# Four attention layers on one core: the bias fill moved from ahead of the first score block to ahead of the sums

## What was changed

The `rel` fill of a tile goes from place 0 (after the first maximum block, ahead of the first score block) to place 5, after the last score block. At place 5 the walk of TensorE now takes the planned fills before it takes the sums of the tile before; no other fill stands at place 5.

```diff
             if t < 12 and u + 2 < UNITS:
-                plan[u][t][0].append(("rel", u + 2, t))
+                plan[u][t][SB].append(("rel", u + 2, t))
...
                     for i in range(SB + 1):
+                        for item in plan[u][t][i]:
+                            fill(item)
                         if i == SB and 0 < tile <= TILES * UNITS:
                             attend(tile - 1)
-                        for item in plan[u][t][i]:
-                            fill(item)
                         if 0 <= u < UNITS and i < SB:
                             fill(("score", tile, i))
```

## The program it belongs to

```python
x = x + layer(_gn(x))
# layer:
q, k, v = qkv[0], qkv[1], qkv[2]                      # qkv = x @ qkv_w + qkv_b
attn = einsum('bqc,bkc->bqk', q * scale, k)           # 2304 x 2304 for each head and image
rel_h = einsum('bhwc,hkc->bhwk', r_q, Rh)             # bias of the key's row, by the query
rel_w = einsum('bhwc,wkc->bhwk', r_q, Rw)             # bias of the key's column
attn = softmax(attn + rel_h[..., :, None] + rel_w[..., None, :])
out = (attn @ v) @ proj_w + proj_b
```

## The kernel as it stood

| | |
|---|---|
| median of three runs | 7361.34 us |
| the profiled execution's own time | 7353.75 us |
| its span | 7352.0 us |
| mean granted TensorE clock | 0.977 of full |
| TensorE matmul busy | 7031.3 us (96%) |
| VectorE / ScalarE busy | 5486.9 us (75%) / 4647.0 us (63%) |
| chain of work that ended last | TensorE 89%, DMA 4%, SyncE's queue 2% |
| L528 exponential of 128 x 512 / 128 x 256, mean of one | 597 ns / 404 ns |
| L761 weight load of a bias matmul, mean of one | 126 ns |

### One profiled run, no edit

How to read it: one execution, slowest core, us unless ns; L and a number is a source line. 1 busy time by engine, 2 the same in 40 slices (tenths; PEclk the granted TensorE clock), 3 DMA queues, 4 the chain that set the end, 5 groups by cost and what they waited for, 6 DMA issues and landing times.

```text
span 7352.0 us, 143490 instructions
## 1 busy us (share of the span) xinstructions
PE 7031.3 (96%) x55904; PEld 4425.8 (60%) x55904; DVE 5486.9 (75%) x10165; ACT 4647.0 (63%) x10033; POOL 931.2 (13%) x966
## 2 busy tenths in 40 slices
PE   6999999999999999999999999999999999999998
PEld 4655656556665565655656566565666656666664
DVE  5776777767777677776778778786777867777773
ACT  1666666666666666665666666666666666666665
POOL 2111101120101101011101111011111011010110
PEclk7999999999999999999999999999999999999999
DMA  5556666556665666656566656665556665666663
GB/s 140 126 138 142 134 137 142 140 139 134 137 152 133 144 131 145 143 134 146 126 144 143 145 138 135 137 147 142 136 134 138 147 144 132 135 147 144 136 135 95
DMA packets 270705, 1013.97 MB, mean 138 GB/s; under 512 B 102544, under 2 KB 155216, under 8 KB 174160
## 3 DMA queue, kind: packets, MB, share of 16 engines
q1 hardware_dynamic: 270032, 1004.79, 60.0%
HBM read 745.26 MB, written 255.69 MB: 136 GB/s over the span
## 4 chain that ended last, share of the span: by engine, by line
PE 89%; DMA 4%; SPq 2%; issue 2%; DVE 1%; ACT 1%; POOL 1%; POOLq 0%; ACTq 0%; DVEq 0%
PE work L750 29%; PE work L741 25%; PE work L815 25%; PE work L761 5%; DMA qk_scratch<-back 2%; DMA moving<-rel_scratch 2%; PE work L799 2%; PE work L780 1%; SPq L366 1%; PE work L788 1%; PE work L767 0%; DVE mpart L632 0%; ACT back L550 0%; POOL back L484 0%; ACT probs L528 0%
## 5 line engine op out<-in xcount | busy, mean ns | idle before, releaser
L632 DVE TENSOR_REDUCE mpart<-work 128x1 f32<-128x512 f32 (+1 forms) x8640 | 5082.6, 630 | 1559.1 <-PE work L750 1540.4
L528 ACT ACTIVATE probs<-work 128x512 f32<-128x512 f32 (+1 forms) x8640 | 4040.8, 558 | 900.8 <-PE work L741 882.0
L741 PE MATMUL work<-moving,keys 113*128 113x512 f32 (+1 forms) x8640 | 3439.1, 399 | 219.8 <-ACT back L550 85.9
L750 PE MATMUL work<-mkeys,hi 128*128 128x512 f32 (+1 forms) x8640 | 3470.4, 404 | 24.3 <-DVEq L647 19.4
L750 PEld LDWEIGHTS work<-mkeys,hi 128*128 128x128 f32 x8640 | 1663.7, 193 | 1154.6 <-DVE mpart L632 824.0
L741 PEld LDWEIGHTS work<-moving,keys 113*128 113x128 f32 x8640 | 1656.6, 192 | 765.7 <-ACT probs L528 191.5
L815 PE MATMUL work<-probs,vall 128*17 128x288 f32 x27648 | 2049.2, 415 | 0.0
L815 PEld LDWEIGHTS work<-probs,vall 128*17 128x17 f32 x27648 | 642.3, 97 | 803.0 <-ACT probs L528 228.8
L469 POOL TENSOR_TENSOR full<-full,hi 128x384 f32<-128x384 f32 x576 | 579.5, 1006 | 1691.0 <-DVE hi L675 1691.0
L511 ACT ACTIVATE full<-work 48x384 f32<-48x384 f32 x576 | 279.1, 485 | 733.8 <-PE work L761 733.8
L474 POOL TENSOR_TENSOR rden<-oraw,rden 128x576 f32<-128x576 f32 x96 | 136.0, 1417 | 4206.6 <-DMA rden<-inverse_scratch 4206.6
(11 more groups left out here) (42 smaller groups left out, 632.9 us busy)
## 6 DMA issues: line engine op xcount, KB each, us to landing
moving<-rel_scratch SPq DMA_DIRECT2D x1728, 144.0 KB
moving<-qk_scratch SPq DMA_DIRECT2D x288, 576.0 KB
rel_scratch<-hi SPq DMA_DIRECT2D x192, 432.0 KB, 5.2
rel_scratch<-full SPq DMA_DIRECT2D x192, 432.0 KB, 5.6
moving<-rel_scratch SPq DMA_DIRECT2D x288, 288.0 KB
image<-qk_scratch SPq DMA_DIRECT2D x96, 576.0 KB, 5.6
keys<-qk_scratch SPq DMA_DIRECT2D x192, 288.0 KB, 4.8
qk_scratch<-split_hi SPq DMA_DIRECT2D x144, 192.0 KB, 2.9
```

The source lines that it names most:

```text
L528: act.activation(probs[:, tile % RING, lo:up], bank[:, 0:up - lo], ACT.Exp).then_inc(act_read, 1)
L632: dve.tensor_reduce(mpart[:, u % 2, q, m:m + 1], bank[:, 0:MSPLIT[m][1] - MSPLIT[m][0]], AX.X, ALU.max)\
L741: pe.matmul(bank[:, 0:up - lo], tile_of(keys[0:K_ROWS, u % 2, :], c, third), moving[0:K_ROWS, slot_of(u, third)[0], lo:up], start=True, st ...
L750: pe.matmul(bank[:, 0:up - lo], hi[:, u % 2, q * P:(q + 1) * P], mkeys[:, u % 2, lo:up], start=True, stop=True).then_inc(for_dve, 1)
```

## On the chip

Change in run time: +1.0%.

The kernel after takes 7437.1 us (median of four runs, 7432.33 to 7441.98), the one before 7362.19 us: 1.0103 times as long, 95% interval 1.0089 to 1.0118. That is 75 us more. The profiled execution took 7434.77 us, with a span of 7433.0 us and a mean granted clock of 0.975.

What follows compares the result with a forecast made beforehand. TensorE was taken to set the time (busy 96% of the span, 89% of the chain of waits). A bias tile going from 3.83 to 3.87 us, times 1152, gave 46 us more: 7405 us, range 7275 to 7470 us.

Steps and rivals of the forecast that it cites:

- The bias tile: TensorE, tile with a fill: 0.09 us load goes, bank wait and 0.12 us load come; 3.83 to 3.87 us, times 1152.
- The way to a faster kernel: Score bank free in time, load hidden under last score block: tile 3.74 us, kernel 7257 us; faster by over 0.2%: 0.28.
- Tile 1: VectorE, which copies the old sums out in this tile, may stall a little more; no size given.
- Tile 0: No term of its own: its fill was counted like every other, 0.04 us more each over 1152 moved fills.

## Looking back

### Why the prediction was right, and which terms it mis-sized

The forecast was 7405 us (7275 to 7470) and slower with a chance of 0.58. Measured were 7437 us, 1.03% slower, inside the range.

The main cause of the outcome is twofold. In the first two of a unit's eighteen tiles (tiles 0 and 1; a unit is one head of one image of one layer) the bias fill had filled time in which something else was waited for anyway, a transfer in tile 0 and VectorE in tile 1. Behind the score blocks it doesn't: of the 75 us, the traces put 64 on these two tiles (37.5 and 26.9). In the other ten tiles that have a fill, the move hides a weight load, but the fill now meets a score bank that is not free, and that takes back all that was won and 18 us more. The fill takes the bank of the third score block, whose exponential ends 2.0 us after the tile's first score block; TensorE comes for it with its last score block, at 1.88 us. The wait and the weight load behind it stand exposed.

Both parts are shown by runs. With the fill of a unit's first tile put back alone, the kernel was 0.50% slower instead of 1.03%. With the exponential of the third score block cut to half of its columns, the kernel after went from 1.03% slower to 0.32% faster than the kernel before, and a tile with a fill from 3.85 us to 3.75; the same cut in the kernel before changed nothing (ratio 1.0000). So the wait with the load behind it costs some 99 us, more than the 75 us of the whole loss, and without it the change would have been a small gain.

Step by step:

- *The bias tile* (a tile with a fill). The argument was that 0.09 us of exposed weight load ahead of the first score block goes, that a wait for the bank and 0.12 us of exposed load come, and that a tile goes from 3.83 to 3.87 us. It went to 3.85 us: the mechanism was right, the net term half as large. It was counted for all twelve tiles, 46 us. Tiles 2 to 11 took 17.6 us more in the trace of the kernel after, and moving their fills alone cost 0.19% (14 us by the ratio, 18 by the medians).
- *The way to a faster kernel.* It was named as the bank being free in time, with the fill starting 1.99 us after the first score block and a tile of 3.74 us. The kernel with the third exponential halved had 1.98 us and 3.74 to 3.76 us. The whole kernel then took not 7257 us, as was said, but 7328: in its trace tiles 2 to 11 took 69 us less than before, and tile 0 took 20 and tile 1 27 us more.
- *Tile 1.* "VectorE may stall one tile a unit a little more" named the term and gave it no size. VectorE's copies of the old sums take 0.81 us between two maxima; the fill ahead of the first score block had given VectorE 0.44 us more between the first two maximum blocks. The tile grew from 3.87 to 4.22 us, 26.9 us over all units in the trace, and the kernel by 0.28% (18 us by the medians) when only this fill was moved.
- *Tile 0.* This step failed. The sum took every bias tile for a busy one and put nothing on the wait at a unit's start. In the 39 starts of units of the five heads that wait there most (heads 0, 1, 9, 10 and 11 of the twelve), the first score block started 3.50 us after the sums of the last tile in the kernel before and 3.65 us in the kernel after, with no fill between: the transfer of the next rows ends the wait, not TensorE. A fill placed ahead of that wait was free. Behind it, it costs its time; from the first score block to the next sums these units went from 2.55 to 3.39 us, 0.84 us more where the fill explains about 0.45. The rest goes with the clock: the pause is longer in one piece, in 29 instead of 24 of 95 starts the granted clock of the stretch is under 0.97, and time multiplied by what was missing of the clock grew from 31 to 48 us. These 39 starts took 38.6 us more from sums to sums, which is the whole loss of tile 0; in the other 56 TensorE lost nothing. No run separates the clock from the fill's own time; this split is read from the traces. With the fill of tile 0 alone put back, the two figures of the clock were 22 starts and 27 us.

The Trainium skill, page "TensorE: Matmul & The Clock Gate", section "HAM oscillation — how this bites in real kernels", tells of the same chain, a wait for a transfer after which the next burst of matmuls runs at half the rate. The trace agrees: granted clock 0.52 after a pause of 2.51 us, and 1.00 after the wait in which the fill stood, with 1.26 us of standing still left of it. The same page, section "Step-by-step: what each phase is for", says that TensorE pulls a weight load ahead under a running matmul. The trace agrees where nothing has to be waited for: with the third exponential halved, the fill's load starts 0.01 us after the last score block does. In the kernel after, behind the wait for the bank, it starts 0.18 us after that block.

So the forecast was near for partly the wrong reason: 46 us were put on all twelve tiles evenly, while by the traces ten tiles gave 18 us and the first two 64 us.

What stays open: the fills of tile 0, of tile 1 and of tiles 2 to 11, moved alone, add up to 0.77% (each known to about 0.11%) against 1.03% (to about 0.15%) for the whole. In the traces most of this gap stands in one place. In nine units, eight of them the first head of one image of a layer, TensorE waits in tile 3 for another transfer. The stretch to the sums in tile 3 took 429.4 us before and 429.3 us with all fills moved, but 416.1 with the fill of tile 0 moved alone, 410.7 with that of tile 1, and 439.8 with those of tiles 2 to 11. So the parts saved 22 us there that the whole did not. It is one trace of each, and whether the parts really act on this wait or it scatters by itself, the runs don't settle.

### What to carry to other kernels

Before work is moved to a later place, see which buffer it takes there and when that buffer's reader is done: with a ring of three, moving a fill behind five others made it wait for an exponential that ended 0.12 us after TensorE came for the bank. Price the tile that is not like the rest. Here a small fill ahead of a wait for a transfer was free, and one ahead of VectorE's odd work gave VectorE room; moved away, each cost its time, and the first also lost some of the granted clock where it left one long pause.

### What the runs showed of the hardware

- In the start shown, TensorE stood still for 2.51 us, and the granted clock was 0.52 in the 3.5 us behind it; behind a pause of 1.26 us with the fill ahead of it the clock stayed at 1.00. At 0.52, score blocks of 512 columns then followed each other every 0.85 us with a maximum block between, instead of 0.47.
- Behind TensorE's wait for the bank the weight load was not hidden. It started 0.18 us after the last score block instead of 0.01 us, and the tile took 0.09 to 0.11 us more than the one that didn't wait.
